# Interaction network on eight cores: the second chunk's layer 1 factors by DMA instead of VectorE shuffles, with a longer run of dummy matmuls

## The edit

Chunk B leaves the list of turned chunks, so its four `left1` tiles come by DMA (four transfers of 128 KB in place of four of 32 KB) and VectorE's three shuffles for it go. GpSimd waits for the transfers of B, not for the shuffles. The dummy matmuls ahead of the (layer 1, B) contraction become five.

```diff
-TURNED = (B_, C_,)
+TURNED = (C_,)
@@
-WARM_UPS = (7, 3)
+WARM_UPS = (7, 5)
@@
             shuffle(unit(2, B_, 3))
-            turn_left1(B_)
             shuffle(unit(2, B_, 0))
             turn_left1(C_)
```

## The program it belongs to

```python
e = jnp.stack([tbl_f[ids[:, f]] for f in range(32)], axis=1)    # (512, 32, 16)
x0 = e; xk = x0; outs = []
for W in (W0, W1, W2):                   # (32,32,64), (32,64,64), (32,64,64)
    xk = relu(einsum('bmd,bhd,mhk->bkd', x0, xk, W))
    outs.append(sum(xk, axis=2))
h = concatenate([outs..., dense_ctx], axis=1)
y = relu(relu(h @ W_top1 + b_top1) @ W_top2 + b_top2) @ W_top3
```

## Baseline

| | |
|---|---|
| time, median of 3 runs | 81.61 us (81.35 to 82.44) |
| the profiled execution's own time | 80.54 us |
| its span, slowest of 8 cores (core 6) | 78.8 us (cores 74.2 to 78.8) |
| busy: TensorE, VectorE, GpSimd, ScalarE | 57.7, 50.1, 43.9, 14.7 us |
| granted TensorE clock of core 6, mean | 0.870 |
| DMA: packets, bytes | 4820, 8.03 MB |

### Profiler output for the unedited kernel

One profiled execution on the slowest core, in us unless ns is written; L12 is line 12 of the kernel. 1 busy time (PEld: TensorE's weight loads), 2 busy tenths in 40 slices (PEclk: granted clock), 3 DMA queues, 4 the chain that ended last, 5 costly groups with the idle time before them and its releaser, 6 DMA issues.

```text
span 78.8 us, 1508 instructions; the slowest of 8 cores (74.2 to 78.8 us)
## 1 busy us (share of the span) xinstructions
PE 57.7 (73%) x468; PEld 39.3 (50%) x468; DVE 50.1 (64%) x134; ACT 14.7 (19%) x44; POOL 43.9 (56%) x33
## 2 busy tenths in 40 slices
PE   0999919700008996079979922999999999999971
PEld 0434217500004414076969901956666666889850
DVE  3002024999109906999179918829999999969340
ACT  3400004000000037400330051150620230030211
POOL 1157686868674560999970049949999950000000
PEclk9999999998555559755599999659999999999999
DMA  0781008202387951249989989999910000000000
GB/s 0 90 228 15 5 8 261 18 12 38 63 98 82 184 149 38 82 173 144 112 216 263 224 152 291 239 247 219 346 57 4 8 0 0 0 0 0 0 8 0
DMA packets 4820, 8.03 MB, mean 102 GB/s; under 512 B 1915, under 2 KB 3324, under 8 KB 4812
## 3 DMA queue, kind: packets, MB, share of 16 engines
q1 hardware_dynamic: 3652, 7.47, 41.4%
q0 software_dynamic: 512, 0.13, 3.7%
q10 hardware_dynamic: 648, 0.33, 1.6%
HBM read 7.73 MB, written 0.20 MB: 101 GB/s over the span
## 4 chain that ended last, share of the span: by engine, by line
PE 35%; DMA 33%; POOL 12%; SPq 10%; issue 6%; DVE 0%; ACT 0%; POOLq 0%; DVEq 0%; ACTq 0%
PE banks L646 23%; DMA x_rep<-x_dram 13%; DMA x<-table_dram,rows 10%; POOL x L371 9%; DMA x_dram<-x 7%; PE banks L648 7%; SPq L301 3%; SPq L314 3%; DMA places_sb<-places_dram 3%; POOL zp L387 3%; PE banks L701 2%; PE banks L752 1%; PE banks L696 1%; SPq L329 1%; SPq L309 1%
## 5 line engine op out<-in xcount | busy, mean ns | idle before, releaser
L521 DVE TENSOR_TENSOR z<-x_bc,banks 128x1024 f32<-128x1024 f32 x23 | 26.9, 1212 | 5.8 <-ACT banks L419 2.1
L646 PE MATMUL banks<-z,w_sb 128*64 128x256 f32 x128 | 22.7, 403 | 0.4 <-DVE z L521 0.4
L387 POOL TENSOR_TENSOR zp<-x_bc,xk 128x1024 f32<-128x1024 f32 x9 | 21.1, 2368 | 1.4 <-ACT xk L419 1.3
L630 PE MATMUL banks<-idle 128*128 128x512 f32 x20 | 13.4, 832 | 10.5 <-DMA x_rep<-x_dram 8.5
L371 POOL DMA_INDIRECT x<-table_dram,rows x16 | 15.4, 965 | 5.5 <-issue 4.3
L646 PEld LDWEIGHTS banks<-z,w_sb 128*64 128x64 f32 x128 | 13.9, 147 | 6.8 <-issue 1.7
L646 PE MATMUL banks<-zp,w_sb 128*64 128x256 f32 x64 | 14.7, 379 | 0.0
L630 PEld LDWEIGHTS banks<-idle 128*128 128x128 f32 x20 | 5.1, 265 | 16.6 <-issue 16.6
L495 DVE STREAM_SHUFFLE x_bc<-x_rep 128x256 f32<-128x256 f32 x36 | 12.9, 443 | 0.0
L387 POOL TENSOR_TENSOR zp<-left,x_rep 128x1024 f32<-128x1024 f32 x3 | 7.1, 2354 | 10.0 <-DMA x_rep<-x_dram 5.6
L648 PE MATMUL banks<-z,w_sb 128*64 128x128 f32 x112 | 8.6, 309 | 3.1 <-DVE z L521 3.1
(11 more groups left out here) (43 smaller groups left out, 30.1 us busy)
## 6 DMA issues: line engine op xcount, KB each, us to landing
x_bc<-x_dram SPq DMA_DIRECT2D x14, 256.0 KB, 7.8
w_sb<-w_dram SPq DMA_DIRECT2D x2, 512.0 KB, 6.9
tower_sb<-tower_dram SPq DMA_DIRECT2D x1, 866.0 KB
early_sb<-early_dram SPq DMA_DIRECT2D x1, 610.0 KB, 4.9
left<-x_dram SPq DMA_DIRECT2D x4, 128.0 KB, 8.3
x<-table_dram,rows POOLq DMA_INDIRECT x16, 2.4
x_rep<-x_dram SPq DMA_DIRECT2D x8, 32.0 KB, 6.2
wt1b_sb<-wt1b_dram SPq DMA_DIRECT2D x1, 160.0 KB
```

What stands on the lines that cost most here:

```text
L387: nc.gpsimd.tensor_tensor(z_slot(x), left, right.unsqueeze(1).broadcast_to([P, x[3], CH]), ALU.mult).then_inc(s_zp, 1)
L521: nc.vector.tensor_tensor(z_slot(x), left, right.unsqueeze(1).broadcast_to([P, x[3], CH]), ALU.mult).then_inc(s_z, 1)
L630: nc.tensor.matmul(psum, idle[:, 0:P], idle[:], start=True, stop=True)
L646: return nc.tensor.matmul(acc(layer, c, 0), w, z_tile, start=first, stop=last)
```

## Forecast, written ahead of the run

It took chunk D's transfers (last gather, store, reload, GpSimd's product), not VectorE, as the bound. 81.6 + 1.5 (added transfers) + 0.2 (dummies) = 83.3 us, 8 times in 10 between 81.2 and 85.2.

## Timing with the edit

Slower: a run takes 1.0% more time than it did.

| | before | after |
|---|---|---|
| time, median (20 runs each) | 81.19 us | 82.12 us |
| ratio, 95% interval | | 1.0103 (1.0059 to 1.0148) |
| profiled execution: own time, span of slowest core | 80.54, 78.8 us (core 6) | 82.04, 80.0 us (core 5) |
| busy: TensorE, VectorE, GpSimd | 57.7, 50.1, 43.9 us | 60.0, 49.1, 43.7 us |
| DMA: packets, bytes | 4820, 8.03 MB | 5204, 8.42 MB |

The change makes the kernel about 1% (0.8 us) slower, half of the forecast 2.1% (83.3 against 81.6 us).

A forecast was written before the change was run, and what follows sets the result against it.

The forecast's parts named there:

- The added 384 KB move chunk D's chain by 1.5 us: DMA from 19.8 us on: 2.9 us of added transfers, 1.4 absorbed by idle engines, 1.5 us delaying chunk D's store.
- The two dummies cost nothing to 0.5 us, as TensorE has idle time ahead of (1,D): TensorE before (1,B): two dummies of 1.8 us each, about 3 us idle before (1,D); 0.2 us entered in the sum.
- 33 or later: TensorE: the added dummies put the (1,B) contraction from 29.4 to about 33 us or later.
- foreseen as a possible gain: TensorE behind the two added dummies: it may get a better clock; no separate size given.
- VectorE's shuffles are worth nothing: VectorE: removing three shuffles, about 1.0 us, gains nothing at the end, as it idles until chunk C's factors land.
- Product (1,B) starts at about the same moment: GpSimd: product (1,B) needs no shuffles but waits for more bytes, so starts at about the same moment.
- From (1,D) on TensorE is nearly gapless, so a loss there is whole: TensorE from GpSimd's product (1,D), at 46.33 us, on: nearly gapless, so chunk D's data delay enters the time whole.

## Afterwards

### Why the time rose by only half of what was forecast

The transfers, which were to cost 1.5 us, cost little, and the best supported cause of the loss is the pair of added dummy matmuls, through TensorE's clock. In one job the changed kernel took 1.0148 (1.0084 to 1.0213) of the time before, and the same kernel with three dummies in place of five 1.0038 (0.9973 to 1.0104); with the dummies alone the ratio was 1.0082 (1.0015 to 1.0149). These intervals overlap, so the traces have to carry the argument. In every profile the cores of one die lose time at unwaited instructions between about 19 and 28 us; on the other die (the unstalled one, cores 4 to 7 before and 0 to 3 after) the slowest core begins the contraction of (layer 1, chunk D) at 48.82 us before and 48.84 us after, and ends 0.9 us later after the change; the clock in 50 to 54 us is 0.61 before and 0.50 after, in 46 to 50 us 0.96 and 0.67. Over 20 such cores each, the stretch from that contraction to the end takes 29.60 us with three dummies and 30.33 with five; at equal start the difference is 0.67 us (standard error 0.21). In the 7 us from that start ten of the 20 cores with five dummies have a mean clock of 0.53 to 0.69 and take 30.3 to 31.4 us to the end; none with three is below 0.76, and at 0.76 or 0.77 the stretch takes 29.7 to 30.0.

This does not account for the whole time. In the profile after the change the slowest core of all (80.0 us) lies on the die with stalls, where the clock was 1.00 from 48 to 55 us before and after; from (1,D) to its end it took 31.1 us, 2.3 of them idle. Why it was the slowest was not found.

- **"The added 384 KB move chunk D's chain by 1.5 us": this step failed.** It set the bytes over a measured rate of 136 GB/s, less the idle share of the DMA engines. But neither that rate nor that share was a limit: on the four unstalled cores the engines moved 125 GB/s over 20 to 26 us before and 160 after, at a busy share of 0.79 and 0.83. The rest was taken up later: on the slowest core of that die the store of C did land about 1.35 us later, but SyncE had had 0.8 us to spare before the change, waiting for D's last gather, so the store of D went only 0.57 us later, and its reload took 0.56 us less. With three dummies, (1,D) started at 46.9 us with the loads and 46.8 without: 0.1 us in place of 1.5, though with standard errors of 0.4 and 0.6 us. The times agree: the loads with the shuffles kept took 0.9999 (0.9950 to 1.0048) of the time before, and with the shuffles gone and three dummies the two readings end at 1.0139 and 1.0104, below the 1.018 that 1.5 us would be. The Trainium skill (DMA: Bandwidth & Descriptors, Queues, rings and completion order) says that a DMA engine takes turns between the queues that have work, packet by packet. That the loads then hold back a gather's queue little would fit the store of D at 28.7 us with and without them (three dummies), though no run here shows the turns themselves.
- **"The two dummies cost nothing to 0.5 us, as TensorE has idle time ahead of (1,D)": the term was 0.2 us and measured about 0.7 to 0.9 on the unstalled die.** The idle time was indeed there, and they were hidden as work. They also took less than forecast: the run grew from 5.46 to 7.41 us, as the clock rose (0.93 in 30 to 32 us), and the (1,B) contraction began at 31.8 us, not 33 or later. What was missed is what they do to the clock. They filled the gap ahead of (1,B), so that the clock stayed at 2.4 GHz in 34 to 38 us; this was foreseen as a possible gain. There it is worth nothing, since TensorE then only arrives sooner and idles longer (4.37 in place of 3.03 us) in front of (1,D), and the half clock falls on the work behind it. Two further dummies right in front of (1,D) kept the clock at 1.00 on these cores and cut the stretch to the end from 30.1 to 29.1 us, which shows that this stretch follows the clock; on the other die, which has under 1 us of idle time there, they put off (1,D) by 1.4 us.
- **"VectorE's shuffles are worth nothing": no gain showed.** With them gone and nothing loaded in their place (GpSimd then reads one tile four times) the ratio was 1.0061 (0.9956 to 1.0167).
- **"Product (1,B) starts at about the same moment": missed, with no effect seen.** It started at 24.2 to 25.2 us after, 25.5 to 26.5 before, on unstalled cores.
- **"From (1,D) on TensorE is nearly gapless, so a loss there is whole": held on the unstalled die's slowest cores.** There the only idle time from (1,D) to the tower's last product is 0.57 us before and 0.56 after; a loss of clock ends up in the time just as a delay of data would. On the slowest core of all after the change it was 2.3 us.

Right in direction, then, with two terms wrong against each other: 1.5 us for the transfers where about 0.1 was seen, and 0.2 for the dummies where about 0.7 was. The direction was partly luck, as the cost came mostly from another term than the forecast's.

Open: how much of the 1% is left for the loads. The changed kernel with three dummies was measured twice, 1.0091 (1.0043 to 1.0139) and 1.0038 (0.9973 to 1.0104); nothing to 0.9% is possible. In the second job the medians of all runs, 80.87 us for the changed kernel and 81.02 with three dummies against 80.20 before, do not show the dummies' cost. Also, five dummies without either loads or shuffles gave a median of 80.88 us against 81.34 before (6 and 11 runs), which does not fit a cost of the dummies by themselves; loads with shuffles and five dummies gave 82.43 us in the same job. It may be that the dummies cost fully only where the loads are added too; no run settles this.

### What to carry to other kernels

Where the clock falls behind idle stretches, as TensorE's did here, ask where the low clock will fall, not only whether it can be avoided: a stretch of half clock in slack time is free, and filling the gap ahead of it may push it onto the critical stretch. Dummy matmuls belong right ahead of the work that is on the chain, inside the wait that precedes it, and only where that wait is long enough: here they gained 1.0 us on the cores that had the wait, put off the others by 1.4 us, and the kernel did not get faster. And do not take the rate and the busy share that the DMA engines showed in one window for their limit: price added transfers by a kernel that loads the same bytes and computes its values as before.

### What the hardware showed unexpectedly

In each of the profiles the four cores of one die, and only these, lose time between about 19 and 28 us at instructions with no wait. VectorE on core 0 of before (timeline; start us, us; idle before):

```profile
20.61 0.44 DVE L495 STREAM_SHUFFLE x_bc<-x_rep 128x256 f32<-128x256 f32 x1 [1.42 <-issue]
22.02 0.01 DVE L495 LOAD_MASK_SELECT x_bc<-x_rep  x1 [0.97 <-issue]
24.27 0.44 DVE L495 STREAM_SHUFFLE x_bc<-x_rep 128x256 f32<-128x256 f32 x1 [2.24 <-issue]
```

and on core 5 of after:

```profile
23.93 0.44 DVE L495 STREAM_SHUFFLE x_bc<-x_rep 128x256 f32<-128x256 f32 x1 [1.43 <-issue]
26.11 0.01 DVE L495 LOAD_MASK_SELECT x_bc<-x_rep  x1 [1.75 <-issue]
27.56 0.44 DVE L495 STREAM_SHUFFLE x_bc<-x_rep 128x256 f32<-128x256 f32 x1 [1.43 <-issue]
```

These shuffles of chunk A wait for nothing and otherwise follow each other every 0.34 us. VectorE loses 5 to 9 us in this way on the die concerned and nothing on the other. Which die it is differs between profiles of the same kernel too (cores 4 to 7 in the first profile of the changed kernel, 0 to 3 in its repeat). The dies still end close to each other (before: 77.2 us in the mean of the stalled die and 76.1 of the other; over ten profiles 77.5 and 77.2), presumably since most of the stall lies ahead of waits. Its cause was not studied. Whoever compares the slowest core of one profile with the slowest of another may compare a stalled core with an unstalled one, as core 6 before and core 5 after would have been here.
